# Reordering a few short pieces of TensorE and ScalarE work in a fused attention and quantized-layer kernel

## The diff under test

- Three idle products fewer stand before Q's first products, and Q and the first part of K go by parts (all high-high, then low-high, then high-low), with waits for each half of a token tile's parts.
- The first products of the values are taken apart: two parts ahead of the turning of tiles 2 and 3, the third in the middle of K's rest, whose low part comes last.
- In slot 24 the last K is copied ahead of the exponentials; two output halves move from slot 25 to slot 24, and one each stays in slots 25 and 26.
- In the slots that end a group the copies of turned tables stand ahead of `widen_inverse`.
- The first of the last two table turnings stands ahead of the token products, the second behind three of them; the waits for the low parts of a token tile go by halves.

```diff
-IDLE_PRODUCTS = (15, 9, 4)
+IDLE_PRODUCTS = (15, 9, 1)
...
             for s in range(SLOTS):
-                if s % GH == 2:
+                if s % GH == 2 or s == HEADS - 2 * GH:
                     for g, m in qk_parts_of_slot(s):
                         keep_projected(g, m)
                 if s % GH != GH - 1 and s < HEADS:
                     exponentials(s + 1)
-                if s % GH == 0:
+                if s % GH == 0 and s != HEADS - 2 * GH:
                     for g, m in qk_parts_of_slot(s):
                         keep_projected(g, m)
...
                     if s + 1 < HEADS:
                         exponentials(s + 1)
-                    widen_inverse(s // GH)
                 for use in fills_of_slot.get(s, []):
                     if use[1] == "weights":
                         weights_turned(*use)
+                if s % GH == GH - 1 and s < HEADS:
+                    widen_inverse(s // GH)
...
-            def first_value_step(n):
-
-                hi, lo = w_hi[pair_home(n)], w_lo[pair_home(n)]
-                pe.wait_ge(w_hi_done, n + 1)
-                for part, (a, w) in enumerate(((xT_hi, hi), (xT_lo, hi), (xT_hi, lo))):
-                    if w is lo:
-                        wait_low(pe, n)
-                    for half in range(HALVES):
-                        pe.matmul(banks[half], a[:, 0, 0:P], w[:, half * 512:(half + 1) * 512],
-                                  start=(part == 0), stop=False)
+            def first_value_step(n, part):
+
+                a, w = ((xT_hi, w_hi), (xT_lo, w_hi), (xT_hi, w_lo))[part]
+                for half in range(HALVES):
+                    pe.matmul(banks[half], a[:, 0, 0:P], w[pair_home(n)][:, half * 512:(half + 1) * 512],
+                              start=(part == 0), stop=False)
+
+            def x_half(n, part, half, t0, t1):
+
+                for kt in range(4 * half, 4 * half + 4):
+                    mm = project_step(n, 3 * kt + part, t0, t1, kt == 0 and part == 0)
+                return mm
+
+            def rest_half(part, half):
+
+                for kt in range(4 * half, 4 * half + 4):
+                    mm = pe.matmul(projection_bank(0, K)[:, QN:SEQ],
+                                   ((w_hi, w_hi, w_lo)[part])[pair_home(qk_chunk(K))][:, kt * P:(kt + 1) * P],
+                                   (xT_hi, xT_lo, xT_hi)[part][:, kt, QN:SEQ],
+                                   start=False, stop=(kt == KT - 1 and part == 1))
+                return mm
...
-            pe.wait_ge(x_lo_done, 2 * OWN)
-            project(0, STEPS)
-            chunk(qk_chunk(K))
-            for i in range(STEPS):
-                project_step(K, i, 0, QN, i == 0)
+            pe.wait_ge(w_hi_done, qk_chunk(Q) + 1)
+            for half in range(2):
+                wait_x_hi(OWN - 1, half)
+                x_half(Q, 0, half, 0, QN)
+            for half in range(2):
+                wait_x_lo(OWN - 1, half)
+                x_half(Q, 1, half, 0, QN)
+            wait_low(pe, qk_chunk(Q))
+            for half in range(2):
+                mm = x_half(Q, 2, half, 0, QN)
+            mm.then_inc(w_used, 1)
+            pe.wait_ge(w_hi_done, qk_chunk(K) + 1)
+            for part in range(2):
+                for half in range(2):
+                    x_half(K, part, half, 0, QN)
+            wait_low(pe, qk_chunk(K))
+            for half in range(2):
+                x_half(K, 2, half, 0, QN)
+            pe.wait_ge(w_hi_done, V_CHUNK + 1)
+            for part in range(2):
+                first_value_step(V_CHUNK, part)
             for t in range(OWN, TILES):
                 turn_x(t)
-            first_value_step(V_CHUNK)
-            pe.wait_ge(x_lo_done, 2 * TILES)
-            for i in range(STEPS):
-                mm = project_step(K, i, QN, SEQ, False)
+            for half in range(2):
+                wait_x_hi(TILES - 1, half)
+                rest_half(0, half)
+            for half in range(2):
+                rest_half(2, half)
+            wait_low(pe, V_CHUNK)
+            first_value_step(V_CHUNK, 2)
+            for half in range(2):
+                wait_x_lo(TILES - 1, half)
+                mm = rest_half(1, half)
             mm.then_inc(w_used, 1)
...
-            pieces = {HEADS - 7 + i: [(2 * i, 0, 0), (2 * i + 1, 0, 0)] for i in range(3)}
+            pieces = {HEADS - 8: [(0, 0, 0), (1, 0, 0)], HEADS - 7: [(2, 0, 0)], HEADS - 6: [(3, 0, 0)],
+                      HEADS - 5: [(4, 0, 0), (5, 0, 0)]}
...
             output_half(KT - 1, 1, 1).then_inc(out_done, 1)
-            pe.wait_ge(x_lo_done, 2 * (TILES + 1))
+            for number, kind, index in fills_of_slot[SLOTS]:
+                turn_weights(number, index)
             for n in range(F_CHUNK, F_CHUNK + KT):
+                if n in (F_CHUNK, F_CHUNK + KT // 2):
+
+                    pe.wait_ge(x_lo_done, 2 * TILES + 1 + (n - F_CHUNK) // (KT // 2))
                 token_layer(n, 0)
-                if n in (F_CHUNK + 1, F_CHUNK + 3):
-                    for number, kind, index in fills_of_slot[SLOTS + (n - F_CHUNK) // 2]:
+                if n == F_CHUNK + 2:
+                    for number, kind, index in fills_of_slot[SLOTS + 1]:
                         turn_weights(number, index)
             turn_x1(1)
             for n in range(F_CHUNK + KT, F_CHUNK + KT + 2):
                 token_layer(n, 0)
-            pe.wait_ge(x_lo_done, 2 * (TILES + OWN))
             for n in range(F_CHUNK, F_CHUNK + KT):
+                if n in (F_CHUNK, F_CHUNK + KT // 2):
+
+                    pe.wait_ge(x_lo_done, 2 * (TILES + 1) + 1 + (n - F_CHUNK) // (KT // 2))
                 token_layer(n, 1)
```

More of the change, by code:

```diff
@@ L1239, in turn_x, with wait_x_hi, wait_x_lo @@
                     mm.then_inc(x_fill, 1)
-            def first_value_step(n):
-                hi, lo = w_hi[pair_home(n)], w_lo[pair_home(n)]
-                pe.wait_ge(w_hi_done, n + 1)
-                for part, (a, w) in enumerate(((xT_hi, hi), (xT_lo, hi), (xT_hi, lo))):
-                    if w is lo:
-                        wait_low(pe, n)
-                    for half in range(HALVES):
-                        pe.matmul(banks[half], a[:, 0, 0:P], w[:, half * 512:(half + 1) * 512],
-                                  start=(part == 0), stop=False)
+            def first_value_step(n, part):
[14 more added lines that the diff above has]
+                return mm
+            def wait_x_hi(t, half):
+                pe.wait_ge(x_hi_done, 2 * t + half + 1)
+            def wait_x_lo(t, half):
+                pe.wait_ge(x_lo_done, 2 * t + half + 1)
             def value_step(kt, t, hi, lo):
```

## The computation

```python
x = x + attention(layernorm(x), Wq, bq, Wk, bk, Wv, bv, Wo, bo)   # softmax(q k^T / sqrt(32), causal) v
h = layernorm(x)
w_l = dequant_kbit(qweight, lut4, 4)
w_h = dequant_kbit(qweight, lut8, 8)
y = where(norm(h) > 64, h @ w_h.T, h @ w_l.T) + bias
x = x + y
```

## The kernel as it stood

| what | value |
|---|---|
| median time of three runs | 251.87 us |
| time of the profiled execution | 251.79 us |
| its span, slowest core (all: 248.8 to 249.9) | 249.9 us |
| TensorE busy | 236.9 us, 95% |
| VectorE busy | 209.7 us, 84% |
| ScalarE busy | 151.9 us, 61% |
| GpSimd busy | 131.8 us, 53% |
| two output halves (4 matmul instructions) | 1.88 us |

### One profiled run, no edit

The page is one execution under the profiler, slowest core; times in us unless marked ns, Lnnn a source line. Parts: engine busy times, 40 slices in busy tenths (PEclk is TensorE's granted clock), DMA queues, the critical chain, the costliest instruction groups (busy, mean ns, idle before and its releaser), DMA issues. The chain is left out here.

```text
span 249.9 us, 4204 instructions; the slowest of 8 cores (248.8 to 249.9 us)
## 1 busy us (share of the span) xinstructions
PE 236.9 (95%) x1545; PEld 179.8 (72%) x1545; DVE 209.7 (84%) x337; ACT 151.9 (61%) x297; POOL 131.8 (53%) x77
## 2 busy tenths in 40 slices
PE   6689999999999989999999999999799999989994
PEld 6688877888886957968768688686545654467884
DVE  3788699999996899999999899997788969887621
ACT  2353571625385967958969589584997994046400
POOL 3186760894658679944994469539002990003000
PEclk9999999999999999999999999999999999999999
DMA  5989533130532200822035003120592009007141
GB/s 127 315 197 336 174 94 108 63 94 0 160 105 78 85 10 0 170 95 73 23 86 159 13 30 102 49 87 1 136 290 81 3 0 168 0 0 140 30 128 46
DMA packets 12839, 24.10 MB, mean 96 GB/s; under 512 B 6256, under 2 KB 6512, under 8 KB 12816
## 3 DMA queue, kind: packets, MB, share of 16 engines
q1 hardware_dynamic: 12176, 21.58, 29.6%
q0 software_dynamic: 640, 2.23, 4.9%
HBM read 22.75 MB, written 1.05 MB: 95 GB/s over the span
## 5 line engine op out<-in xcount | busy, mean ns | idle before, releaser
L574 POOL TENSOR_SCALAR look<-masks,lut_diff,lut 128x1024 f32<-128x1024 uint16 x37 | 81.2, 2205 | 19.1 <-DVE masks L921 16.6
L1166 PE MATMUL k_ps<-xT_hi,w_hi 128*128 128x256 f32 (+1 forms) x120 | 42.5, 354 | 0.3 <-DVE xT_lo L863 0.3
L905 DVE COPY_PREDICATED ffn_w<-masks,look 128x1024 int32<-128x1024 uint16 x24 | 40.4, 1682 | 0.9
L689 ACT ACTIVATE probs<-probs,neg_max 128x256 f32<-128x256 f32 x64 | 38.6, 609 | 2.8 <-DVE neg_max L881 2.8
L1166 PE MATMUL k_ps<-xT_lo,w_hi 128*128 128x256 f32 (+1 forms) x120 | 40.1, 334 | 0.0
L1166 PE MATMUL k_ps<-xT_hi,w_lo 128*128 128x256 f32 (+1 forms) x120 | 40.1, 334 | 0.0
L697 ACT ACTIVATE turned_probs<-pt_ps 128x768 f32<-128x768 f32 x32 | 25.9, 808 | 20.0 <-PE pt_ps L1197 19.9
L905 DVE COPY_PREDICATED look<-masks,look 128x1024 int32<-128x1024 uint16 x24 | 36.8, 1534 | 1.0
L574 POOL TENSOR_SCALAR ffn_w<-masks,lut_diff,lut 128x1024 f32<-128x1024 uint16 x5 | 9.2, 1832 | 42.1 <-DVE masks L921 42.1
L1197 PEld LDWEIGHTS pt_ps<-ident,probs 128*128 128x128 f32 x192 | 21.4, 141 | 10.8 <-issue 10.7
L1197 PE MATMUL pt_ps<-ident,probs 128*128 128x128 f32 x192 | 27.0, 277 | 1.3 <-ACT turned_probs L697 1.3
(11 more groups left out here) (234 smaller groups left out, 534.6 us busy)
## 6 DMA issues: line engine op xcount, KB each, us to landing
early<-w_chunks SPq DMA_DIRECT2D x16, 512.0 KB, 4.4
w_raw<-w_chunks SPq DMA_DIRECT2D x12, 512.0 KB, 5.9
ffn_w<-x SPq DMA_DIRECT2D x8, 256.0 KB, 7.4
late<-w_chunks SPq DMA_DIRECT2D x2, 512.0 KB, 6.0
last<-w_chunks SPq DMA_DIRECT2D x2, 512.0 KB, 9.6
late<-x SPq DMA_DIRECT2D x2, 512.0 KB, 10.4
late<-bo POOLq DMA_DIRECT2D x2, 512.0 KB, 6.3
late<-fbias POOLq DMA_DIRECT2D x2, 512.0 KB, 5.6
```

What stands on the lines that cost most here:

```text
L574: pool.tensor_scalar(look_buffer(o, j).bitcast(F32), low_bit, lut_diff[:, o, j:j + 1], lut[:, o, 2 * j:2 * j + 1], ALU.mult, ALU.add).then ...
L689: act.activation(row, row, ACT.Exp, scale=-1.0, bias=neg_max[g % 2][:, t, h:h + 1], accum_out=sums[g % 2][:, t, h:h + 1]).then_inc(exp_don ...
L905: counted(dve.copy_predicated(look_buffer(o, dst), masks[:, plane], look_buffer(o, src)))
L1166: return pe.matmul(bank[:, t0:t1], w[:, kt * P:(kt + 1) * P], xt[:, kt, t0:t1], start=start, stop=(i == STEPS - 1 and t1 == (QN if n % 2 = ...
```

## On the chip

Faster: a run takes 1.6% less time than it did.

The changed kernel takes 248.06 us (median of four runs, 247.42 to 248.42) against 251.72 us for the kernel before on the same chip: ratio 0.9844, 95% interval 0.981 to 0.9878. It is 3.66 us faster. The profiled execution took 248.09 us; its span is 246.3 us on the slowest core (245.0 to 246.3), where it was 249.9 us. Four executions in which cores of one or both dies show a lower granted clock, one of the kernel with its beginning put back (266.02 us) and three of the kernel before (269.35 to 277.5 us), are left out of the times here.

What follows compares the result with a forecast made beforehand. TensorE, busy 95% of the span, was taken as the bound. Terms 1.4 + 1.2 + 0.3 + 0.9 + 0.15 = 3.95 us would give 247.9; with about half a microsecond back, 248.4 us, range 247.3 to 250.6.

Steps and rivals of the forecast that it cites:

- The beginning: Before and at Q's start: Q about 1.1 us earlier, K's rest by parts 0.3 us more; sum 1.4 us.
- The step that VectorE doesn't eat the early gain: Beginning: after its first masks VectorE idles 1.9 us for ScalarE's high value weights, so it doesn't eat the gain.
- half a microsecond off the sum for waits that would come back: VectorE, busy 97% of some stages: about half a microsecond expected back as waits for maxima or low parts.
- The middle: Before the turning at 180.03: two output halves fill TensorE's 1.29 us wait, the last K copied earlier; 1.2 us.
- The wait of 0.31 us for a table copy ahead of the last group's product: At 202.72: the table copy waited for now stands ahead of the inverse; 0.3 us.
- The first token products: Before 221.64: a table turning fills 0.71 us (0.45 net), first half of low parts comes about 0.65 earlier; 0.9 us.
- The halved wait for token tile 1: End, at token tile 1: halving the wait gives about 0.15 us.
- The way to the other side: ScalarE, held at the last K, delays exponentials of slots 25 to 28; VectorE returns the early gain: 253.3 us; slower 0.05.

## Looking back

### Why the prediction was right

The forecast was 248.4 us, range 247.3 to 250.6, and the kernel takes 248.06 us. The main cause of the measured 3.66 us is what the forecast named: short pieces of TensorE work were put where TensorE stood waiting, and waits for two halves were made waits for one, while the engines that feed it moved along. With any one of the three places put back alone, TensorE's last products start later by 0.92 us (the beginning), 1.21 us (slot 24: the last K copied behind the exponentials and the two output halves in slot 25 again) and 1.47 us (the order and the waits of the token products), and the sum, 3.60 us, is close to the 3.62 us by which the changed kernel's last products lead. That doesn't make them independent: a fourth edit, the table copies ahead of the inverse, stayed in all three runs, and how much of its gain arrives depends on the others.

- The beginning, forecast 1.4 us: right in size. Q starts 1.10 us earlier by the medians of the cores (forecast 1.1), and the first value product 1.47 us (forecast 1.4). One reading under it was wrong: the eight idle instructions in the row are four products of two, so three products fewer leave two instructions, which end at 13.66 and not at 13.9. It cost nothing, since ScalarE's high parts, and not the idle products, set when Q starts.
- The step that VectorE doesn't eat the early gain, since it waits 1.9 us for the high value weights there: only half right, and this is the step that failed. VectorE did move 1.47 us at that wait, and then lost 0.6 us in one predicated copy that took 1.95 instead of 1.35 us because a GpSimd instruction was not yet done. TensorE gave back 0.65 us by slot 24, against the kernel before; with the beginning alone put back, the lead that it loses by then is 0.42 us, and the other 0.2 us have no cause shown. The forecast took half a microsecond off the sum for waits that would come back, without naming this collision. With that GpSimd instruction moved to ScalarE, the copy took 1.33 us, the lead at slot 24 was 1.56 us and the kernel 247.28 us.
- The middle, forecast 1.2 us for filling the 1.29 us wait with two output halves: 1.12 us from slot 24 to slot 28. With slot 24 put back alone, slot 28 comes 1.01 us later and the last products 1.21 us. The copy of the last K ahead of the exponentials did free the bank in time: with only this put back the halves waited 0.33 us and the last products came 0.43 us later.
- The wait of 0.31 us for a table copy ahead of the last group's product, forecast 0.3 us: the lead grows by 0.39 us at that product, and 0.26 us of it are there at the first token turning, where TensorE starts 0.05 us behind VectorE's tile. With slot 24 or the copy of the last K put back, 0.05 or 0.06 us arrive. This part was not run alone.
- The first token products, forecast 0.9 us for a table turning that fills a wait of 0.71 us and for needing only half of the low parts: 0.93 us by the traces, and 0.98 us with the order and the waits of the token products put back. The forecast doesn't say how its parts (0.45 and 0.65 us) make 0.9, so the close figure is partly luck.
- The halved wait for token tile 1, forecast 0.15 us: mis-sized. It is worth 0.48 us, measured with only this wait put back. The forecast took the bracket's 0.17 us of idle time for the whole price. When nothing stops them each product starts before the one ahead has ended (0.24 us apart at 0.40 us each), and the bracket doesn't count that.
- The way to the other side, a delay through ScalarE in slots 25 to 28: it did not come. One wait of 0.18 us for ScalarE is left at slot 27. The 253.3 us given for it is worked out from no row.

By the differences between the two traces the sum works out as 1.47 - 0.65 + 1.12 + 0.26 + 0.93 + 0.49 = 3.62 us at the last products, and 3.73 us at the end of the span. Two terms were off with opposite signs (0.65 given back where 0.5 were expected, 0.49 for the last wait where 0.15 were), and partly made each other good.

### What to carry to other kernels

Where an engine is busy for 95% of the time, gains are single waits: list them, and for each ask which piece of later work has its operands by then, and whether its bank is free. A gain at the start arrives at the end only if the second busiest engine keeps the lead as well, so look at what a shift makes run side by side on VectorE and GpSimd. And price a wait of TensorE by the distance between starts, with and without it, not by the idle time in the bracket.

### What the runs showed of the hardware

- The same VectorE instruction, a predicated copy of 128 x 1024, takes 1.28 to 1.38 us with GpSimd idle (core 0 of the changed kernel). Beside a GpSimd instruction 17 of its 39 copies take 1.31 to 1.39 us too, and 22 take 1.52 to 2.20 us; and a table leaf (one `TENSOR_SCALAR` of 128 x 1024 that GpSimd does for a looked-up table), by the records of single ones, takes 1.2 us alone and 2.3, 3.2 or 4.5 us beside VectorE's copies, masks and subtractions. So an earlier start of VectorE's work by 1.5 us, against 0.3 us of GpSimd's, changed the length of the work itself. The Trainium skill, "SBUF — State Buffer", section "Who interferes with whom", has it that a VectorE instruction with two SBUF inputs contends with a GpSimd instruction that reads SBUF, and that the ports they share are an exclusive lock. The trace agrees: in the changed kernel the copy that starts at 37.76 while a leaf runs until 38.49 takes 1.94 us, and 1.33 us with that leaf moved to ScalarE. On the four cores read (0, 3, 5 and 6) that copy ends 1.19 to 1.21 us behind the leaf's end, wherever that falls, while the copy just ahead of it, which follows on VectorE's work without a pause, keeps its usual length and the leaf grows to 4.5 us. So taking turns fits the rows better than both running slowly, though no row shows an engine standing still inside an instruction.
- A stop of TensorE costs more than its idle time: with the halved wait for token tile 1 made whole again it is 0.45 us by starts, 0.18 us in the bracket. (The profile models the ends of products, so an idle time rests on a modelled end; the starts do not.) The Trainium skill, "TensorE: Matmul & The Clock Gate", section "Step-by-step: what each phase is for", says that the drain of one matmul overlaps the fill of the next in a stream. The trace agrees: the products of 512 columns start 0.23 to 0.24 us apart while each lasts 0.39 to 0.40 us, and the first behind a stop lasts 0.50 us and its successor starts 0.34 us later.
